# Multi-head edge stage of a graph network: carried item registers, a constant ninth score column, a maximum copied by ScalarE and a subtraction done in PSUM

### What does this kernel compute?

```python
q = (x @ Wq + bq).reshape(N, heads, C)
k = (x @ Wk + bk).reshape(N, heads, C)
v = (x @ Wv + bv).reshape(N, heads, C)
e = (edge_attr @ We).reshape(E, heads, C)
key_e = k[src] + e
alpha = jnp.sum(q[dst] * key_e, axis=-1) / jnp.sqrt(jnp.asarray(C, x.dtype))
m = jax.ops.segment_max(alpha, dst, num_segments=N)
p = jnp.exp(alpha - m[dst])
denom = jax.ops.segment_sum(p, dst, num_segments=N)
w = p / (denom[dst] + 1e-16)
msg = (v[src] + e) * w[..., None]
agg = jax.ops.segment_sum(msg.reshape(E, heads * C), dst, num_segments=N).reshape(N, heads, C)
```

### What was edited?

Four things change in the multi-head stage. A new class `Coming` carries block and tile of an item in registers from item to item: VectorE and ScalarE prepare item n + 1 during step n, load a word every four items, and otherwise add one bit to the value before. The score tile gets a ninth column for each group of heads with the constant BIG, so it runs through transpose, scan and the multiply with the last columns, and the instruction that wrote this column goes; the scan has 36 rows in place of 32. The copy of the new maximum to the running maximum goes from VectorE to ScalarE. The subtraction of the edge maximum from the score goes from VectorE to TensorE: a product of the negated identity with the scores starts the PSUM group to which the products of the edge maximum are added, and the exponential reads PSUM with a scale of -1.

```diff
+class Coming:
+    def prepare(self, n):
+        if not 0 <= n < ITEMS:
+            return
+        k = n % PACK
+        if k == 0:
+            self.word = self.eng.value_load(self.g.item_words[0:1, n // PACK:n // PACK + 1])
+        for at, known, most in ((0, self.blocks, BLOCKS - 1), (1, self.tiles, NODE_TILES)):
+            if k == 0:
+                value = (self.word >> 9) & 127 if at else self.word & 511
+            else:
+                value = known[n - 1] + ((self.word >> (14 + 2 * k + at)) & 1)
+            known[n] = self.g.nc.s_assert_within(
+                self.eng.snap(value), 0, most,
...
+    LOGITS = J * (H + 1)
...
-        reset = sb(g, ph, f"reset_{kind}", [J * H, U, P])
-        prefix = sb(g, ph, f"prefix_{kind}", [J * H, 2, P])
+        reset = sb(g, ph, f"reset_{kind}", [LOGITS, U, P])
+        prefix = sb(g, ph, f"prefix_{kind}", [LOGITS, 2, P])
+        minus = sb(g, ph, "minus_ident", [P, P])
...
-            alpha = sb(g, ph, f"alpha_{kind}", [P, U, J * H])
+            alpha = sb(g, ph, f"alpha_{kind}", [P, U, J, H + 1])
...
         def _(dve):
-            items = Items(g, dve, 5)
+            items = Coming(g, dve)
+            items.prepare(0)
             if multi:
                 V.memset(one[:], 1.0)
+                V.memset(alpha[:, :, :, H:H + 1], BIG)
+                V.tensor_scalar(minus[:], g.ident[:], -1.0, None, ALU.mult)
...
                     V.tensor_tensor(out=kv[:, u1 % 4],
-                                    in0=in_ring(items, u, 1, 0, 2 * D).rearrange("p j (a c) -> p j a c", a=2),
+                                    in0=in_ring(items.block(m1), 0, 2 * D).rearrange("p j (a c) -> p j a c", a=2),
...
+                items.prepare(n + 1)
...
-                    V.tensor_tensor_scan(prefix[:, p2], reset[:, u2], ps_a[0:J * H, 0:P], -BIG, ALU.add, ALU.max)\
+                    V.tensor_tensor_scan(prefix[:, p2], reset[:, u2], ps_a[0:LOGITS, 0:P], -BIG, ALU.add, ALU.max)\
...
-                    V.tensor_scalar(ends[:, p2, :, H:H + 1], last, BIG, None, ALU.mult)
-                    V.tensor_tensor(out=ends[:, p2, :, 0:H],
-                                    in0=ps_f[:, 0:J * H].rearrange("p (j h) -> p j h", j=J),
-                                    in1=last.to_broadcast([P, J, H]), op=ALU.mult).then_inc(E["ends"].sem, 1)
+                    V.tensor_tensor(out=ends[:, p2], in0=ps_f[:, 0:LOGITS].rearrange("p (j h) -> p j h", j=J),
+                                    in1=last.to_broadcast([P, J, H + 1]), op=ALU.mult).then_inc(E["ends"].sem, 1)
...
-                if has(m3, ITEMS):
-
-                    E["edge_max"].wait(dve, m3)
-                    E["weight"].wait(dve, m3 - 2)
-                    V.tensor_tensor(out=gap[:, p3], in0=logits(u3).rearrange("p (j h) -> p j h", j=J),
-                                    in1=edge_max, op=ALU.subtract).then_inc(E["gap"].sem, 1)
-                    E["drop"].wait(dve, m3)
-                    V.tensor_copy(kept, fresh[:, p3]).then_inc(E["kept_max"].sem, 1)
-            rolled(dve, ITEMS, U, 5, step, items.begin)
+            rolled(dve, ITEMS, U, 5, step)
...
         def _(pe):
...
-                    E["gap"].wait(pe, m3 - 1)
+                    E["weight"].wait(pe, m3 - 1)
+                    T_.matmul(edge_max, minus[:], alpha[:, u3, :, 0:H], start=True, stop=False)
                     for j in range(J):
-                        i = T_.matmul(edge_max[:, j], onehotT[:, u3, j], fresh[:, p3], start=True, stop=True)
+                        i = T_.matmul(edge_max[:, j], onehotT[:, u3, j], fresh[:, p3], start=False, stop=(j == J - 1))
                     i.then_inc(E["edge_max"].sem, 1)
...
         def _(act):
-            items = Items(g, act, 0, 4)
+            items = Coming(g, act)
+            items.prepare(0)
...
                     S_.activation(onehot[:, u1], turned, ACT.Copy).then_inc(E["onehot"].sem, 1)
+                items.prepare(n + 1)
...
                     S_.activation(factor[:, f3], drop[:, p3], ACT.Exp).then_inc(E["factor"].sem, 1)
-                    E["gap"].wait(act, m3)
-                    if multi:
-                        E["partial"].wait(act, m3 - 2)
-                        i = S_.activation(message[:, p3, :, :, HEAD_DIM:HW].rearrange("p j h c -> p j (h c)"),
-                                          gap[:, p3], ACT.Exp)
...
+                    kept = g.run_max[:, ds(items.tile(m3), 1), 0:H].rearrange("p t h -> p (t h)")
+                    S_.activation(kept, fresh[:, p3], ACT.Copy).then_inc(E["kept_max"].sem, 1)
+                    E["edge_max"].wait(act, m3)
+                    E["partial"].wait(act, m3 - 2)
+                    S_.activation(message[:, p3, :, :, HEAD_DIM:HW].rearrange("p j h c -> p j (h c)"), edge_max,
+                                  ACT.Exp, scale=-1.0).then_inc(E["weight"].sem, 1)
```

More of the change, by code:

```diff
@@ L607, in tile, with __init__, block @@
         return self._unpacked(U + u - lag, 1)
+class Coming:
+    def __init__(self, g, eng):
+        self.g, self.eng = g, eng
+        self.blocks, self.tiles, self.word = {}, {}, None
+    def prepare(self, n):
[11 more added lines that the diff above has]
+                self.eng.snap(value), 0, most,
+                skip_runtime_bounds_check_because="the item list was clamped to it on the chip")
+            known.pop(n - U, None)
+    def block(self, n):
+        return self.blocks[n]
+    def tile(self, n):
+        return self.tiles[n]
 EDGE_SIGNALS = ("rel", "onehot", "kv", "prod", "alpha", "scan", "ends", "shown", "peak", "fresh_max",
@@ L662, in edge_stage @@
         factor = sb(g, ph, f"factor_{kind}", [P, 4, H])
-        gap = sb(g, ph, f"gap_{kind}", [P, 2, J, H])
         if multi:
@@ L696, in edge_stage, with in_ring @@
         block = ph.enter_context(nc.Block())
[L698 to L704, removed]
+        def in_ring(at, a, b):
+            slot = ds(at & (R - 1), 1)
             return ring[:, slot, :, a:b].rearrange("p r j w -> p (r j) w")
@@ L752, in step @@
                 if H > 1:
-                    src = src.unsqueeze(1).to_broadcast([J, H, P])
+                    src = src.unsqueeze(1).to_broadcast([J, H + 1, P])
                 sp.dma_start(reset[:, u], src).then_inc(g.block_words_loaded[u], 16)
@@ L791, in step @@
                 if has(m5, ITEMS):
-                    a5 = g.acc[:, ds(items.tile(u, 5), 1), 0:acc_w]
+                    a5 = g.acc[:, ds(items.tile(m5), 1), 0:acc_w]
                 if multi and has(m5, ITEMS):
@@ L813, in step @@
                     E["message"].wait(dve, m1 - 4)
-                    dve.wait_ge(blocks_ready, items.block(u, 1) + (1 + blocks_base))
+                    dve.wait_ge(blocks_ready, items.block(m1) + (1 + blocks_base))
                     V.tensor_tensor(out=kv[:, u1 % 4],
-                                    in0=in_ring(items, u, 1, 0, 2 * D).rearrange("p j (a c) -> p j a c", a=2),
+                                    in0=in_ring(items.block(m1), 0, 2 * D).rearrange("p j (a c) -> p j a c", a=2),
                                     in1=ps_e[:].rearrange("p (j c) -> p j c", j=J).unsqueeze(2)
                                     .to_broadcast([P, J, 2, D]), op=ALU.add).then_inc(E["kv"].sem, 1)
+                items.prepare(n + 1)
                 if has(m2, ITEMS):
@@ L823, in step @@
                     loaded(dve, g.block_words_loaded, resets_base, m2, u2)
-                    V.tensor_tensor_scan(prefix[:, p2], reset[:, u2], ps_a[0:J * H, 0:P], -BIG, ALU.add, ALU.max)\
+                    V.tensor_tensor_scan(prefix[:, p2], reset[:, u2], ps_a[0:LOGITS, 0:P], -BIG, ALU.add, ALU.max)\
                      .then_inc(E["scan"].sem, 1)
                 if has(m3, ITEMS):
-                    kept = g.run_max[:, ds(items.tile(u, 3), 1), 0:H].rearrange("p t h -> p (t h)")
+                    kept = g.run_max[:, ds(items.tile(m3), 1), 0:H].rearrange("p t h -> p (t h)")
                     E["peak"].wait(dve, m3)
@@ L877, in step @@
                 if has(m2, ITEMS):
-                    last = g.last_cols[:, ds(items.block(u, 2) * J, J)].unsqueeze(2)
+                    last = g.last_cols[:, ds(items.block(m2) * J, J)].unsqueeze(2)
                     E["prefix"].wait(dve, m2)
                     E["tile_max"].wait(dve, m2 - 2)
-                    V.tensor_scalar(ends[:, p2, :, H:H + 1], last, BIG, None, ALU.mult)
-                    V.tensor_tensor(out=ends[:, p2, :, 0:H],
-                                    in0=ps_f[:, 0:J * H].rearrange("p (j h) -> p j h", j=J),
-                                    in1=last.to_broadcast([P, J, H]), op=ALU.mult).then_inc(E["ends"].sem, 1)
+                    V.tensor_tensor(out=ends[:, p2], in0=ps_f[:, 0:LOGITS].rearrange("p (j h) -> p j h", j=J),
+                                    in1=last.to_broadcast([P, J, H + 1]), op=ALU.mult).then_inc(E["ends"].sem, 1)
                 if has(m1, ITEMS) and not pool_k:
                     E["prod"].wait(dve, m1)
```

(40 more changed lines are left out.)

### What does the profiler show before the change?

The page is one execution under the profiler, slowest core; times in us unless marked ns, Lnnn a source line. Parts: engine busy times, 40 slices in busy tenths (PEclk is TensorE's granted clock), DMA queues, the critical chain, the costliest instruction groups (busy, mean ns, idle before and its releaser), DMA issues. The chain is left out here.

```text
span 7775.0 us, 172563 instructions
## 1 busy us (share of the span) xinstructions
PE 5932.8 (76%) x37309; PEld 4155.9 (53%) x37309; DVE 4784.0 (62%) x14388; ACT 3450.7 (44%) x7692; POOL 4475.9 (58%) x4707
## 2 busy tenths in 40 slices
PE   4555656666655787887888878875789999999998
PEld 3455555555632555555555555543455555666666
DVE  4444555556655888888888888862444455555552
ACT  2233333333433555555555555541344444444441
POOL 0777777777712666655555544420577777777740
PEclk6777888889876888888888888886899999999995
DMA  2334444444445555555554444434445555555542
GB/s 82 85 82 83 84 86 86 88 90 91 91 121 151 144 141 136 135 131 130 126 126 121 123 121 118 118 94 121 109 109 113 115 118 118 122 122 123 120 91 62
DMA packets 1265911, 860.46 MB, mean 111 GB/s; under 512 B 637234, under 2 KB 1156368, under 8 KB 1264888
## 3 DMA queue, kind: packets, MB, share of 16 engines
q1 hardware_dynamic: 1089720, 437.53, 24.2%
q0 software_dynamic: 175168, 411.90, 22.5%
HBM read 779.46 MB, written 69.42 MB: 109 GB/s over the span
## 5 line engine op out<-in xcount | busy, mean ns | idle before, releaser
L728 POOL DMA_INDIRECT ring_multi<-kv_rows,src_cols x1564 | 1515.4, 969 | 1479.9 <-DVE kv L815 697.7
L1132 POOL DMA_INDIRECT ring_single<-h_rows,src_cols x1564 | 1479.7, 946 | 865.3 <-issue 469.4
L1132 POOL DMA_INDIRECT ring_pool<-pool_rows,src_cols x1564 | 1478.3, 945 | 683.2 <-issue 456.0
L935 PE MATMUL ps_e_multi<-w_edge,attrT 64*128 64x512 f32 x976 | 598.3, 696 | 426.2 <-DVE kv L815 365.0
L1235 PE MATMUL ps_s_pool<-ident,row_pool 128*128 128x128 f32 x1952 | 365.5, 319 | 710.2 <-ACT row_pool L1277 707.7
L1277 ACT ACTIVATE row_pool<-ring_pool 128x520 f32 x488 | 308.9, 633 | 1159.1 <-POOLq L1123 1152.1
L1199 DVE CUSTOM_DVE_ANT_0 masked_pool<-mask_pool,ps_s_pool,start_pool 128x512 f32<-128x512 bf16 x488 | 364.9, 748 | 625.3 <-PE ps_s_pool L1235 548.6
L1248 PE MATMUL ps_p_pool<-row_pool,probT_pool 128*128 128x129 f32 x3904 | 668.4, 326 | 55.6 <-DVE probT_pool L1212 55.4
L815 DVE TENSOR_TENSOR kv<-ring_multi,ps_e_multi 128x1024 f32<-128x1024 f32 x488 | 596.0, 1221 | 176.0 <-issue 160.3
L1235 PEld LDWEIGHTS ps_s_pool<-ident,row_pool 128*128 128x128 f32 x1952 | 253.9, 160 | 797.1 <-issue 764.3
L925 PE MATMUL ps_p_multi<-message_multi,onehot 128*128 128x136 f32 x3904 | 675.3, 328 | 0.8 <-issue 0.8
(11 more groups left out here) (216 smaller groups left out, 12042.4 us busy)
## 6 DMA issues: line engine op xcount, KB each, us to landing
dst_pool<-in_dst_rows SPq DMA_DIRECT2D x488, 128.0 KB
dst_multi<-in_dst_rows SPq DMA_DIRECT2D x488, 128.0 KB
dst_single<-in_dst_rows SPq DMA_DIRECT2D x488, 128.0 KB
query_multi<-query_parts SPq DMA_DIRECT2D x488, 96.0 KB
cols<-query_cols SPq DMA_DIRECT2D x488, 64.0 KB
ring_pool<-pool_rows,src_cols POOLq DMA_INDIRECT x1564
ring_multi<-kv_rows,src_cols POOLq DMA_INDIRECT x1564
ring_single<-h_rows,src_cols POOLq DMA_INDIRECT x1564
```

The costliest lines, as they stand in the source:

```text
L728: pool.indirect_dma_start(out=ring[:, u, j, :], out_offset=None, in_=rows, in_offset=bass.IndirectOffsetOnAxis(ap=g.src_cols[:, c:c + 1], ...
L935: T_.matmul(ps_e[:], attrT[:, u % 2], w_edge[:].rearrange("k j c -> k (j c)"), start=True, stop=True).then_inc(E["edge"].sem, 1)
L1132: pool.indirect_dma_start(out=ring[:, u, j, :], out_offset=None, in_=rows, in_offset=bass.IndirectOffsetOnAxis(ap=g.src_cols[:, c:c + 1], ...
```

### How long did it take before?

| what | value |
|---|---|
| median of 3 runs | 7774.57 us |
| lowest to highest | 7767.42 to 7775.0 us |
| profiled execution, own time | 7776.76 us |
| its span | 7775.0 us |
| PE busy, share of the span | 76% |
| VectorE (DVE) busy | 62% |
| ScalarE (ACT) busy | 44% |
| GpSimd (POOL) busy | 58% |
| mean granted TensorE clock | 0.856 |
| first and last start of the kv addition (L815) | 2489.9 and 5191.6 us |

### What was expected?

VectorE (83% busy) and TensorE (80%) nearly share the limit. Savings of 0.60 us, less 0.08, plus 0.05, give 0.57 us times 488 items, 278 us: 7775 to 7497 us; predicted 7495 us, range 7390 to 7610 us.

### What happened to the run time?

The edit saved 4.6% of the run time.

| | before | after |
|---|---|---|
| median, 4 runs each | 7772.76 us | 7415.62 us |
| lowest to highest | 7767.42 to 7775.0 us | 7412.77 to 7419.11 us |
| ratio, 95% interval | | 0.9542 (0.9525 to 0.9558) |
| mean granted clock, profiled execution | 0.856 | 0.890 |
| mean time of an item of the multi-head stage | 5.55 us | 4.80 us |

The kernel is 357 us faster. The time of an item is the distance from the first to the last start of the kv addition over 487; 0.75 us less on each of 488 items is 366 us, so all of the gain lies in this stage. The kernel before was also measured beside the experiments, so its time differs a little from series to series.

What follows compares the result with a forecast made beforehand.

Steps and rivals of the forecast that it cites:

- The three VectorE instructions: Multi-head stage, VectorE: dropping column multiply, subtraction and copy frees about 0.08 us each, together 0.24 us an item.
- The pause of 0.18 us at the turn of eight items: VectorE before the multiply of acc, when item words are loaded: carried registers should remove all 0.18 us an item.
- About half of the 0.36 us before kv: VectorE idle before the kv addition, mostly on issue: carried registers should save 0.18 us an item; slot address still computed there.
- The 0.38 us wait on the prefix transpose: VectorE's wait in the multi-head stage, 0.38 us an item, was claimed to stay, so no saving was counted.
- The clock was to give back 0.05 us: TensorE, multi-head stage: fewer pauses should keep its clock up a little more often, paying back perhaps 0.05 us an item.
- The product on TensorE: Added float32 product, at most 0.25 us by the transpose of prefix, mostly filling a wait; charged 0.08 us an item.
- The prediction's way to the other side: TensorE already sets the pace: added product costs its full 0.25 us an item, 122 us, about 7897 us; slower's chance 0.07.

### Why was the prediction right in its direction and short in its size?

The prediction gave 7495 us with a range of 7390 to 7610 us; the kernel took 7415.62 us, 357 us less than before where 278 had been summed. The outcome has two main causes. VectorE loses a pause and three instructions an item, worth about 205 us together; and TensorE's granted clock in the stage rises from 0.86 to 0.96, worth about 144 us. The clock was tested with useless products: products of the identity with itself into an unread part of PSUM, 8 to 32 in a step, where TensorE waits. They alone made the kernel before 198 us faster (7765.04 to 7567.04 us, clock of the stage 0.86 to 0.99) and the kernel after only 54 us (7415.62 to 7361.98 us), so the change had already won back 144 us of that loss. The other 205 us are what is left between the two kernels with the clock held up: VectorE's busy time accounts for 0.23 us an item of it (4.56 to 4.33 us), 112 us, and most of the rest is the idle time of the pause. These are differences between series of runs: by the ratios to the kernel before of each series, the kernel after gained 44 us in place of 54, and the change had won back about 154.

Term by term, an item:

- The three VectorE instructions were counted at 0.24 us, by the distance of their starts and not by their durations of 184 + 170 + 232 ns. VectorE's busy time fell from 4.59 to 4.34 us: right.
- The pause of 0.18 us at the turn of eight items was to go. It went, from 71.8 us to 0.0 in the same window: right. With the carried registers alone the kernel was 210 us faster, more than this idle time is worth (0.18 x 488 = 88 us), for two reasons. The turn costs more than this one wait: with the clock held up by useless products a step with a turn is 2.1 us longer than the others, 0.26 us an item or 127 us. And the pause had also let TensorE's clock fall: of 720 us at half clock in the stage before, 410 lay right behind the turns, and with the registers alone 413 of the 720 us were left.
- About half of the 0.36 us before kv was to go. It is still 0.33 us: wrong by 0.15 us. Of it 0.25 us are still put down to issue; the slot address is still computed there, which is a likely cause but was not tested. A larger share, 0.08 us, now waits for the gathered rows. The preparation itself is hidden: the scan right behind it idles 0.4 us in sum over 459 items. The Trainium skill, Advanced Engine Details and Errata, section Sequencer Loop, says: "Other engine instructions can be read & queued while ucode executes"; the trace fits this, in that the register work beside the kv addition held up no instruction behind it.
- The 0.38 us wait on the prefix transpose was to stay. This is the step that failed: it fell to 0.08 us. It was not a fixed wait but the mark of the half clock. After the turn the edge product took 2.04 us in place of 1.12; with the clock held up by useless products alone this wait was 8.3/465 = 0.02 us while every pause of VectorE remained; and in the kernel after without its product of the negated identity, at a clock of 0.87, it was back at 0.32 us.
- The clock was to give back 0.05 us. It gave back 0.40 us in the kernel before when held up (5.55 to 5.15 us), of which the change got about 0.3 (144 us over 488 items). This is the same 0.30 us by which the wait on the prefix transpose fell, seen from TensorE, and not a second gain.
- The product on TensorE was charged 0.08 us. Its sign was wrong: taken away from the kernel after, it made the kernel 105 us slower (7520.9 us, clock 0.96 to 0.87), and 8 useless products in every step brought that back and more (7356.69 us, clock 0.99). It lies in time in which TensorE waited, and helps to hold the clock.

The measured savings, 0.25 + 0.18 + 0.03 + 0.30 us, come to about the 0.75 us by which an item got shorter. That the time fell inside the range is in part luck: 0.15 us too much before kv stood against 0.30 us of wait that was thought fixed.

The prediction's way to the other side was that TensorE already sets the pace, so that the product is paid in full. It was wrong for the same reason: with the clock held up, the kernel after took 7361.98 us with the product and 7356.69 us without it, though TensorE was busy 107 us longer with it. VectorE sets the pace there, busy 2007.67 of 2187 us.

The two halves of the change add up within the noise: the carried registers alone gave 210 us, the three moves alone (constant column, copy on ScalarE, subtraction in PSUM) 141 us, together 357 us. Without the product, the moves add only 7555.44 - 7520.9 = 35 us to the registers; so most of their worth in this kernel hangs on work that keeps TensorE's clock up.

### What carries over to other kernels?

Where TensorE's clock in a stage is below full and the stage is a chain between TensorE and another engine, a wait on TensorE isn't a constant of the sum. Look at the windows after a pause, and count a pause with the slow products that follow it: here a turn of eight items cost 2.1 us of pause, and the clock cost about 3 us more in every eight items (0.40 x 8), with somewhat over half of the time at half clock right behind the turn (410 of 720 us). The price of a few products more on TensorE, placed where it waits, can be negative; a run with useless products in that wait tells at once how much the clock costs. Short VectorE instructions are priced by the distance of their starts, here 0.08 us in place of about 0.2.

### What did the runs show of the hardware?

The granted clock stands at 0.50 or 1.00 in every clock record of these runs, 1.2 or 2.4 GHz. The Trainium skill, TensorE: Matmul & The Clock Gate, section Part 1: The HAM clock gate (the "warmup" mystery), says that the default state is throttled and that activity releases the throttle; the traces agree, with 0.50 in the kernel before for about 6 us after TensorE had been busy 0.70 and 0.69 of 2 us, and 0.99 over the whole stage with useless products. Not expected was a fall without a long wait: in the kernel after without its product TensorE was busy 1.69 and 1.56 of 2 us, with no wait above 0.69 us from 3530 us on, and the clock still fell to 0.50. Nor does a low busy time show a fall by itself: in the same trace TensorE was busy 1.31 of 2 us from 3522 us on, and the clock stood at 1.00 until after 3534 us.
